# A fused attention and feed-forward kernel: identity products of the first output row tile placed behind the second's weight products, half of the low parts on GpSimd, last bias added with layer 3's

## The edit

- `last` on TensorE is split into `row_products` (the weight products of a row tile) and `row_inputs` (its identity products: first the eight of `hTb`, then the eight of `loS`). For row tiles 0 and 1 of a chunk the order is now products 0, products 1, inputs 0, inputs 1; row tiles 2 and 3 follow one by one.
- The low parts (`rest`) 0 to 3 of each chunk stay on VectorE, 4 to 7 go to GpSimd.
- The bias of layer 5 is added to that of layer 3 once at the start, so the low part is a plain subtraction; the rounding to `hTb` in block 1 subtracts it again.
- VectorE does chunk A's four low parts after the last take of chunk B, and in the last layer does the eight scalings of chunk B before the statistics of row tile 0.

```diff
@@ gpsimd
+                def rest(gg, e, j):
+                    g.wait_ge(a_g, c1(gg, 2, e) + j // 2 + 1)
+                    g.wait_ge((g_hb, a_hb)[e], s2(gg, 1) + j + 1)
+                    g.tensor_tensor(out=t4(sl(loS[e], j, 512)), in0=t4(sl(hTf[e], j, 512)), in1=hb(e, j),
+                                    op=ALU.subtract).then_inc(g_lo, 1)
...
-                    g.tensor_copy(out=hb(0, m), in_=t4(sl(hTf[0], m, 512))).then_inc(g_hb, 1)
+                    if b:
+                        g.wait_ge(v_b1, 8)
+                        g.tensor_scalar(out=hb(0, m), in0=t4(sl(hTf[0], m, 512)), scalar1=sl(bcol, 5, NJ)[:, m:m + 1],
+                                        scalar2=None, op0=ALU.add).then_inc(g_hb, 1)
+                    else:
+                        g.tensor_copy(out=hb(0, m), in_=t4(sl(hTf[0], m, 512))).then_inc(g_hb, 1)
...
+                        else:
+                            for e in range(2):
+                                for j in range(4, NJ):
+                                    rest(gg, e, j)
@@ tensor
+                def row_products(g, e, ss, before):
...
+                    for h in range(2):
+                        bank = row_bank(f)[:, h * 512:(h + 1) * 512]
+                        for j in range(NJ):
+                            if ss == 0 and h == 0:
+                                t.wait_ge(a_g, c1(g, 2, e) + j + 1)
+                            t.matmul(bank, lhsT=gT[e][:, j * 512 + ss * 128:j * 512 + (ss + 1) * 128],
+                                     rhs=W[5][:, j * 1024 + h * 512:j * 1024 + (h + 1) * 512],
+                                     start=(j == 0), stop=False)
+                        if ss == 0 and before is not None:
+                            variance(*before, 6 + h)
+
+                def row_inputs(g, e, ss):
+                    f = cf(g, e, ss)
+                    for o in range(NJ):
+                        dst = row_bank(f)[:, o * 128:(o + 1) * 128]
+                        t.matmul(dst, lhsT=hTb[e][:, ss * 1024 + o * 128:ss * 1024 + (o + 1) * 128],
+                                 rhs=ident[:], start=False, stop=False)
+                    for o in range(NJ):
+                        dst = row_bank(f)[:, o * 128:(o + 1) * 128]
+                        if ss == 0:
+                            t.wait_ge((v_lo, g_lo)[o // 4], 4 * (2 * g + e) + o % 4 + 1)
+                        mm = t.matmul(dst, lhsT=loS[e][:, o * 512 + ss * 128:o * 512 + (ss + 1) * 128],
+                                      rhs=ident[:], start=False, stop=(o % 4 == 3))
+                    mm.then_inc(p_f, 1)
+
                 def last(g, e, before):
                     t.wait_ge(d_wl[5], 16)
...
+                    row_products(g, e, 0, before)
+                    row_products(g, e, 1, None)
+                    row_inputs(g, e, 0)
+                    row_inputs(g, e, 1)
+                    for ss in range(2, 4):
+                        row_products(g, e, ss, None)
+                        row_inputs(g, e, ss)
@@ vector
+                v.tensor_tensor(out=sl(bcol, 3, NJ), in0=sl(bcol, 3, NJ), in1=sl(bcol, 5, NJ),
+                                op=ALU.add).then_inc(v_b1, 1)
+                v.wait_ge(v_b1, 7)
+                v.tensor_scalar(out=sl(bcol, 5, NJ), in0=sl(bcol, 5, NJ), scalar1=-1.0, scalar2=None,
+                                op0=ALU.mult).then_inc(v_b1, 1)
...
-                    v.scalar_tensor_tensor(out=t4(sl(loS[e], j, 512)), in0=t4(sl(hTf[e], j, 512)),
-                                           scalar=bcol[:, 5 * NJ + j:5 * NJ + j + 1], in1=hb(e, j),
-                                           op0=ALU.add, op1=ALU.subtract).then_inc(v_lo, 1)
+                    v.tensor_tensor(out=t4(sl(loS[e], j, 512)), in0=t4(sl(hTf[e], j, 512)), in1=hb(e, j),
+                                    op=ALU.subtract).then_inc(v_lo, 1)
...
-                            if b == 2 and m >= 5:
-                                for j in range(3 * m - 15, min(3 * m - 12, NJ)):
+                            if b == 2 and m == 7:
+                                for j in range(4):
                                     rest(g, 0, j)
...
-                            row_stats(g, 0, 0)
                             for j in range(NJ):
                                 scaled(g, b, 1, j)
-                            for ss in range(1, 4):
-                                row_stats(g, 0, ss)
-                                for j in range(3 * ss - 3, min(3 * ss, NJ)):
-                                    rest(g, 1, j)
+                            row_stats(g, 0, 0)
+                            row_stats(g, 0, 1)
+                            rest(g, 1, 0)
+                            rest(g, 1, 1)
+                            row_stats(g, 0, 2)
+                            rest(g, 1, 2)
+                            rest(g, 1, 3)
+                            row_stats(g, 0, 3)
@@ scalar
-                    a.copy(out=hb(1, m), in_=t4(sl(hTf[1], m, 512))).then_inc(a_hb, 1)
+                    if b:
+                        a.wait_ge(v_b1, 8)
+                        a.activation(out=hb(1, m), in_=t4(sl(hTf[1], m, 512)), func=AF.Identity,
+                                     bias=sl(bcol, 5, NJ)[:, m:m + 1], scale=1.0).then_inc(a_hb, 1)
+                    else:
+                        a.copy(out=hb(1, m), in_=t4(sl(hTf[1], m, 512))).then_inc(a_hb, 1)
...
-                    a.wait_ge(v_lo, 8 * (2 * g + e) + 8)
+                    a.wait_ge(v_lo, 4 * (2 * g + e) + 4)
+                    a.wait_ge(g_lo, 4 * (2 * g + e) + 4)
```

More of the change, by code:

```diff
@@ L214, in build @@
         a_y, a_rstd, a_g, a_hb, a_fo, a_rs3 = (sem(n) for n in ("a_y", "a_rstd", "a_g", "a_hb", "a_fo", "a_rs3"))
-        g_tw, g_sq, g_hb = (sem(n) for n in ("g_tw", "g_sq", "g_hb"))
+        g_tw, g_sq, g_hb, g_lo = (sem(n) for n in ("g_tw", "g_sq", "g_hb", "g_lo"))
         p_pq, p_pt, p_vp, p_av = (sem(n) for n in ("p_pq", "p_pt", "p_vp", "p_av"))
@@ L790, in lin2 @@
                             variance(*before, 6 + m)
+                def row_products(g, e, ss, before):
+                    f = cf(g, e, ss)
+                    if f % 8 >= 3:
+                        t.wait_ge(a_fo, f - 2)
+                    elif g:
+                        t.wait_ge(a_fo, f - 4 if f % 8 == 2 else f - 1)
+                    else:
+                        t.wait_ge(a_pt, NPT)
+                        t.wait_ge(a_raw, NT)
+                    if f % 8 % 3 == 2:
+                        t.wait_ge(v_y, s1(g, 2) + 8)
+                    for h in range(2):
[8 more added lines that the diff above has]
+                            variance(*before, 6 + h)
@@ L792, in last @@
                 def last(g, e, before):
                     t.wait_ge(d_wl[5], 16)
[L794 to L823, removed]
```

## What the kernel has to compute

```python
x = x + ln(attn(ln(x)))       # causal attention, 1024 wide, one head
x = x + ln(ffn(ln(x)))        # ln without gamma, beta

def ffn(h):                   # 3 blocks, 6 linear layers of 1024 x 1024
    for blk in range(3):
        i0, i1 = 2 * blk, 2 * blk + 1
        y = lin(h, i0)        # h @ dequant(q[i0], s[i0]).T + bias[i0] + (h @ la.T) @ lb.T
        y = gelu(ln(y) * gamma[blk] + beta[blk])
        y = lin(y, i1)
        h = y + h
    return h
```

## Where the time went without the edit

| what | before |
|---|---|
| median of 3 runs | 1689.45 us (1687.76 to 1910.21) |
| profiled execution, its own time | 1679.69 us |
| its span, slowest core (the eight: 1666.4 to 1678.1) | 1678.1 us |
| TensorE matmuls busy | 1578.8 us (94%) |
| VectorE busy | 995.6 us (59%) |
| ScalarE busy | 818.1 us (49%) |
| GpSimd busy | 612.7 us (37%) |
| weight products of `lin1` (L763, chunk B into PQf), mean of one | 379 ns |
| GELU of chunk B (L1274), mean of one | 809 ns |

### Its profile

The page is one execution under the profiler, slowest core; times in us unless marked ns, Lnnn a source line. Parts: engine busy times, 40 slices in busy tenths (PEclk is TensorE's granted clock), DMA queues, the critical chain, the costliest instruction groups (busy, mean ns, idle before and its releaser), DMA issues.

```text
span 1678.1 us, 29169 instructions; the slowest of 8 cores (1666.4 to 1678.1 us)
## 1 busy us (share of the span) xinstructions
PE 1578.8 (94%) x8816; PEld 765.7 (46%) x8816; DVE 995.6 (59%) x1817; ACT 818.1 (49%) x1405; POOL 612.7 (37%) x716
## 2 busy tenths in 40 slices
PE   5999989999999989999987999999999999899997
PEld 2444445555554444444443444444444444444444
DVE  1775533536775766668674653953666643954658
ACT  4571404535453543535375554554555554644545
POOL 0000000003786867778642353043341443143440
PEclk9999999999999999999998999999999999999999
DMA  8682200215675785777767100420006000240004
GB/s 252 189 260 56 89 25 1 77 51 144 200 222 186 212 254 165 218 221 224 223 203 230 43 26 1 147 80 1 26 26 201 1 26 0 84 143 1 26 22 155
DMA packets 71670, 197.75 MB, mean 118 GB/s; under 512 B 15072, under 2 KB 15456, under 8 KB 71520
## 3 DMA queue, kind: packets, MB, share of 16 engines
q1 hardware_dynamic: 40416, 114.95, 21.1%
q0 software_dynamic: 26496, 64.16, 13.4%
q10 hardware_dynamic: 4608, 16.78, 3.3%
HBM read 142.46 MB, written 54.53 MB: 117 GB/s over the span
## 4 chain that ended last, share of the span: by engine, by line
PE 60%; DVE 13%; DMA 11%; issue 8%; POOL 4%; ACT 3%; DVEq 1%; SPq 0%; ACTq 0%; POOLq 0%
PE PQf L763 11%; DMA sct<-scT 6%; PE AV L706 6%; PE PQf L786 6%; PE AV L763 6%; PE AV L635 5%; PE PQf L670 4%; PE AV L670 3%; PE AV L786 3%; PE AV L661 2%; PE PQf L661 2%; PE AV L745 2%; POOL tw L521 2%; DVE xr L1034 2%; PE PQf L587 2%
## 5 line engine op out<-in xcount | busy, mean ns | idle before, releaser
L706 PE MATMUL AV<-RK,ptr 128*128 128x512 bf16 x1056 | 252.5, 380 | 1.9 <-ACT xr L1230 1.8
L548 POOL TENSOR_TENSOR gTA<-yA 128x512 bf16<-128x512 f32 x96 | 101.6, 1061 | 336.9 <-ACT yA L1195 336.9
L476 POOL DMA_DIRECT2D qwt<-qwT x96 | 58.1, 605 | 399.9 <-PE AV L706 399.9
L1222 ACT COPY ptr<-PT 128x512 bf16<-128x512 bf16 (+3 forms) x144 | 78.6, 546 | 247.2 <-PE PT L695 247.1
L548 POOL TENSOR_TENSOR gTB<-xr 128x512 bf16<-128x512 f32 x96 | 121.6, 1277 | 94.2 <-DVE xr L1025 94.2
L706 PEld LDWEIGHTS AV<-RK,ptr 128*128 128x128 bf16 x1056 | 97.4, 98 | 95.1 <-issue 4.2
L521 POOL TENSOR_TENSOR tw<-tw,sct 128x512 f32<-128x512 f32 x96 | 123.8, 1290 | 44.7 <-DMA sct<-scT 39.1
L763 PE MATMUL PQf<-hTbA,RK 128*128 128x512 bf16 x512 | 123.8, 389 | 5.1 <-DMA hTbA<-h0s 5.1
L670 PE MATMUL PQf<-RK,qT 128*128 128x512 bf16 (+2 forms) x528 | 122.7, 375 | 5.7 <-DVE qT L919 5.7
L1025 DVE TENSOR_SCALAR xr<-PQf,b1c 128x512 f32<-128x512 f32 x64 | 47.5, 743 | 131.9 <-PE PQf L763 131.9
L763 PE MATMUL PQf<-hTbB,RK 128*128 128x512 bf16 x512 | 120.9, 379 | 0.0
(11 more groups left out here) (194 smaller groups left out, 3066.5 us busy)
## 6 DMA issues: line engine op xcount, KB each, us to landing
qwt<-qwT POOLq DMA_DIRECT2D x96, 256.0 KB, 4.6
sct<-scT POOLq DMA_DIRECT2D x96, 256.0 KB, 5.6
xr<-x ACTq DMA_DIRECT2D x32, 512.0 KB, 5.3
xr<-x SPq DMA_DIRECT2D x32, 512.0 KB, 6.1
x2s<-xr SPq DMA_DIRECT2D x32, 512.0 KB, 5.2
wfs<-wst POOLq DMA_DIRECT2D x48, 256.0 KB, 5.0
RK<-wfs SPq DMA_DIRECT2D x6, 2048.0 KB, 16.7
h0s<-x2nT SPq DMA_DIRECT2D x32, 256.0 KB, 5.3
```

Source lines behind the costliest of these rows:

```text
L548: g.tensor_tensor(out=sl(gT[e], m, 512), in0=ya, in1=ya, op=ALU.mult).then_inc(g_sq, 1)
L706: mm = t.matmul(AV1[:, h * 512:(h + 1) * 512], lhsT=ptr[:, (k % 2) * 512 + b * 128:(k % 2) * 512 + (b + 1) * 128], rhs=val(c, b, h), start ...
L1222: a.copy(out=ptr[:, (k % 2) * 512:(k % 2) * 512 + w * 128], in_=PT[y % 2][:, 0:w * 128]).then_inc(a_pt, 1)
```

## Forecast, written ahead of the run

TensorE, 94% busy, was taken to bound the last layer of each pair; 14.4 us saved minus about 7 us of new waits, taken as 8, gave 1681 us, down from 1689, 8 times in 10 between 1673 and 1690.

## On the chip

The kernel now needs 0.62% more time.

The changed kernel is slower: the ratio of its time to the kernel before, in runs on the same chip, is 1.0062 (95% interval 1.0051 to 1.0073), with medians of 1696.46 and 1684.84 us over eight runs each. Two of the runs of the changed kernel and one of the kernel before took 8 to 13% longer, with the cores of one die at a lower granted clock; the ratio, here and in the experiments, leaves such runs out. Forecast were 1681 us and a gain. The profiled execution took 1695.75 us, its slowest core spans 1694.2 us.

What follows compares the result with a forecast made beforehand.

Steps and rivals of the forecast that it cites:

- 14.4 us of waiting: Last layer, TensorE: wait for last GELU 8.1 us, slow products 3.3, chunk B's low parts 3.0, over four pairs.
- about 7 us of new waits: Last layer: TensorE waits for chunk B's last GELU, 1 to 2 us a pair, about 7 us in all.
- the prediction's own chain of 14.9 us: From the deviation's end: scalings 4.91, statistics about 1.9, two takes of 1.11, twice four GELUs at 2.91 us.
- 12.5 + 1.5: TensorE work: rest of row tile 1, identity products, row tiles 2 and 3, about 12.5 us; asks last GELU 1.5 later.
- The net of the last layer, 7 to 8 us: Last layer, four pairs: 14.4 us saved minus 7 us of new waits, 7 to 8 us less; 8 taken.
- The strongest way to the other side: Late take of row tile 0 holds row tile 3's bank, chain slips 5 us a pair, 20 against 14.4: 1695 us.
- Their order alone saves nothing: TensorE's last layer: same number of matmuls remains, so order saves nothing, but gives low parts 3.4 us more to arrive.

## Looking back

### Why the prediction missed

The prediction said 1681 us, 8 less than before; measured was a ratio of 1.0062 (1.0051 to 1.0073), some 10 us more. Point by point:

- **That 14.4 us of waiting would go from the last layer.** Right. TensorE's 8.1 us wait for chunk A's last GELU vanished, the products behind it went from a mean of 405 to 379 ns, and no wait for chunk B's low parts (3.0 us before) is left.
- **That about 7 us of new waits would come, from the longer chain to chunk B's GELU.** Too small, and wrong in place. The waits are 10.2 us: 7.2 for the PSUM bank of row tile 3, which is free only when ScalarE has taken row tile 0, 1.7 for GpSimd's low parts, and 1.3 for the GELU (0.3 us a pair; the prediction's own chain of 14.9 us, against 12.5 + 1.5, leaves 0.9 us a pair and not the 1 to 2 that it booked). One term was undersized because VectorE and GpSimd slow each other: the eight scalings were put at 4.91 us from the kernel before, where GpSimd was idle, and took 6.82 us in the changed kernel: the two that ran beside GpSimd's low parts took 1.64 us each, the six behind them 0.68 us each. With all low parts on VectorE, and chunk B's row tiles one by one, the eight took 4.90 us, the wait for the bank fell to 3.6 us, and the last layer was 1.5 us a pair shorter than with GpSimd's half. The Trainium skill, page "GPSIMD Engine Reference", section "Key points", has GpSimd share its SBUF interfaces with VectorE and contend with VectorE instructions that have two SBUF inputs; both instructions here, the low part and the scaling, have two, and this trace agrees, with the 0.68 and 1.64 us just given.
- **The net of the last layer, 7 to 8 us.** Nearly right, in part by luck: 1.4, 1.7, 1.9 and 1.9 us in the four pairs, 6.8 us together. The 14.4 us that went and the 10.2 us that came make only 4.2; the other 2.6 us are two waits of 1.3 us for the squares of chunk B, which stood in this layer before, are gone, and had not been booked.
- **The strongest way to the other side,** 1695 us, from the bank of row tile 3 held for 5 us a pair, with slow products behind it. Its number is near the measured 1696.46 us by chance: the bank cost 1.8 us a pair, and the sixteen products behind it ran at full pace, in 3.61 us.
- **The step that failed: that this net is the kernel's.** "Their order alone saves nothing" was taken to mean that it costs nothing, and the sum stopped at the last layer's end. The main cause of the measured outcome is that chunk B's first row tile is completed one tile's weight products later, which leaves VectorE idle for 5.0 us; then it starts the statistics of one tile every 4.28 us, with row outputs between them, nearly the pace of TensorE's 4.35, so that the lag stays. The next pair's first takes wait behind it: its first layer went from 16.6 to 21.6 us at two of the three places and from 16.9 to 22.8 at the third, 15.9 us together, and the end of the kernel behind the last matmul from 8.6 to 12.1 us, against the 6.8 us gained. With chunk B alone put back to one row tile after the other the kernel ran at 0.9955 (0.9934 to 0.9975) of the time before, and these stretches were back at 16.7 to 17.0 and 8.7 us. With that order alone put into the kernel before it ran at 1.0115 (1.0073 to 1.0158), with 22.5 to 23.0 us. With TensorE's order kept as changed and only two of VectorE's row outputs moved into its idle time it ran at 0.998 (0.9964 to 0.9995).
- **The share of the clock in it.** At the three starts TensorE's wait grew from 4.3 to 14.0 us in total, 9.7 of the 15.9 us. The rest goes with TensorE's clock. At the second of them the wait grew by 3.1 us (1.59 to 4.67) of 5.9, and the same matmuls behind it (two tiles of products and three sums of squares) took 6.95 us, from 1293.97 to 1300.92, instead of 4.09, from 1289.98 to 1294.07: after the 4.67 us without a matmul the granted clock was 0.50 for 5 us. At the other two starts it was 0.50 behind the wait as well (1098.5 to 1101.5 and 1491 to 1494 us). Granted clock by stretch, core 5, changed kernel (length, TensorE busy, count, clock, DMA share, GB/s):

```profile
1284.00:1289.00 5.00, 5.00 (x27) 1.00 1.02 343
1289.00:1294.00 5.00, 0.33 (x3) 0.90 1.05 298
1294.00:1299.00 5.00, 5.00 (x12) 0.50 0.83 326
1299.00:1304.00 5.00, 5.00 (x23) 0.92 0.00 0
```

  Half of full speed is the lower of the two levels, 1.2 against 2.4 GHz. In the kernel before, with 1.59 us of waiting, the clock stayed at 1.00 here:

```profile
1288.00:1293.00 5.00, 3.41 (x17) 1.00 0.93 325
```

- **The rival that the profile suggests,** GpSimd's late squares, which the list of waits names. They are late because ScalarE's takes are late: GpSimd stood idle for 23.12 us before them. The 14.0 us fell to 4.6 with GpSimd's work unchanged and only chunk B's order put back, and rose from 4.3 to 14.2 us in the kernel before, with no low part on GpSimd, when chunk B's order alone was changed.

What the parts of the change are worth follows from the same runs. Chunk A's new order is needed once the low parts come behind the last take: with both chunks in the old order the ratio was 1.0017 (1.0000 to 1.0033), against 0.9955 with chunk B alone in it. GpSimd's half of the low parts loses 1.5 us a pair. Without it, and with chunk B in the old order, the kernel ran at 0.9926 (0.9906 to 0.9946) of the time before, the lowest ratio of all that were measured. The bias's move was not tried by itself.

### What to carry to other kernels

When work on the bounding engine is put off to hide one wait, ask who was waiting for that work's completion, and whether the consumer's queue has slack behind it: a consumer that needs as long per tile as the producer does not make up a late start, and the bill comes at the next stage. Cut both traces by stage, beyond the edited lines, before summing. And a wait booked to an engine that itself was idle (here GpSimd's squares) is to be followed back to the engine whose queue is full.

### What the runs showed of the hardware

- Moving half of an elementwise job from VectorE to GpSimd did not halve it: four subtractions on each took 5.43 and 6.29 us, where VectorE alone did all eight in 5.92 us. One VectorE subtraction (128x512, f32 and bf16 to bf16) took 0.68 us in the median of its 32 in the kernel without GpSimd's low parts, and 1.36 us in the mean, 1.64 at most, of those four.
- On GpSimd the rounding of a 128x512 f32 tile to bf16 took 0.61 us in the median as a plain copy and 1.56 us with a bias per partition added. It lay off the critical path here: no wait of TensorE from 1040 to 1710 us is put down to it.
- A wait of 2.0 us slowed what follows it at two of four places. In the kernel before, core 5, TensorE waited 1.93, 2.00, 2.03 and 2.03 us for the last GELU of chunk A. Behind the second and the fourth the next eight products took 3.55 and 3.08 us and the granted clock of the 5 us stretch was 0.66; behind the first and the third they took 1.89 us at 1.00. The length of the wait alone did not decide it. The second place:

```profile
1247.33 3.55 PE L810 MATMUL AV<-RK,gTA 128*128 128x512 bf16 x8
```

```profile
1247.00:1252.00 5.00, 5.00 (x29) 0.66 0.58 210
```
